# Local attention: the sums of squares in the even units, and q and k of a lane's first tile projected one unit earlier

**Profiler page.** The page is one execution under the profiler, slowest core; times in us unless marked ns, Lnnn a source line. Parts: engine busy times, 40 slices in busy tenths (PEclk is TensorE's granted clock), DMA queues, the critical chain, the costliest instruction groups (busy, mean ns, idle before and its releaser), DMA issues. The chain is left out here.

```text
span 9345.0 us, 154680 instructions
## 1 busy us (share of the span) xinstructions
PE 8015.3 (86%) x54570; PEld 5701.6 (61%) x54586; DVE 6607.5 (71%) x13012; ACT 5609.8 (60%) x9939; POOL 1405.6 (15%) x1289
## 2 busy tenths in 40 slices
PE   6777777999897888888869999578888888879998
PEld 5666665777674444444457777456665666656666
DVE  7999998677566999999953332767664666566776
ACT  6777776777445777777744443255552555427775
POOL 0000000000121000000001111244441344310002
PEclk8888888999998888888879999799999999899999
DMA  1000000000000222122120000000000000000000
GB/s 31 0 0 0 0 0 4 1 0 0 10 0 17 74 74 74 74 74 74 74 83 0 0 0 0 2 7 0 0 0 10 1 0 0 4 7 1 0 0 21
DMA packets 54626, 167.30 MB, mean 18 GB/s; under 512 B 8074, under 2 KB 31200, under 8 KB 37728
## 3 DMA queue, kind: packets, MB, share of 16 engines
q1 hardware_dynamic: 54496, 165.56, 5.0%
HBM read 157.13 MB, written 8.42 MB: 18 GB/s over the span
## 5 line engine op out<-in xcount | busy, mean ns | idle before, releaser
L1968 ACT ACTIVATE l1a_bond<-l1a_bond,l1a_pos 128x512 f32<-128x512 f32 x1024 | 654.3, 712 | 263.2 <-DVE l1a_bond L1709 260.6
L857 ACT ACTIVATE l1f_hT<-l1f_pH,l1f_b 128x512 f32<-128x512 f32 x512 | 351.8, 687 | 503.7 <-PE l1f_pH L776 495.4
L1709 DVE TENSOR_TENSOR l1a_bond<-l1a_a_bond,l1a_b_bond_in 128x2048 f32<-128x2048 f32 x256 | 585.6, 2288 | 33.4 <-DVE l1a_prod L1665 18.5
L395 DVE TENSOR_TENSOR_SCAN l0a_state<-l0a_decay,l0a_drive 128x1024 f32<-128x1024 f32 x256 | 584.3, 2282 | 33.4 <-ACT l0a_decay L581 33.4
L1713 DVE TENSOR_TENSOR l1a_dmg<-l1a_a_dmg,l1a_b_dmg 128x2048 f32<-128x2048 f32 x256 | 584.8, 2284 | 0.0
L711 DVE SCALAR_TENSOR_TENSOR l1f_r<-l1f_pY,l1f_gates,l1f_r 128x128 f32<-128x128 f32 x512 | 144.1, 344 | 622.7 <-PE l1f_pY L784 622.7
L1787 PEld LDWEIGHTS l1a_p<-l1a_prod,ident 128*128 128x128 f32 x4096 | 484.0, 197 | 154.1 <-issue 80.1
L2475 POOL TENSOR_TENSOR l2t_inv<-l2t_n,minus_half 128x16 f32<-128x16 f32 x128 | 420.0, 3281 | 1032.5 <-DVE l2t_n L2380 1032.2
L494 PE MATMUL l0a_pY<-l0a_prod,ident 128*128 128x256 f32 x2048 | 560.6, 423 | 1.1 <-DVE l0a_prod L400 1.1
L1787 PE MATMUL l1a_p<-l1a_prod,ident 128*128 128x128 f32 x4096 | 503.3, 283 | 56.6 <-DVE l1a_prod L1665 47.6
L575 ACT ACTIVATE l0a_dta<-l0a_dt,l0a_floor,l0a_a_neg 128x255 f32<-128x255 f32 x1024 | 528.4, 591 | 3.6 <-DVEq L352 3.6
(11 more groups left out here) (475 smaller groups left out, 19351.3 us busy)
## 6 DMA issues: line engine op xcount, KB each, us to landing
l1a_window<-val_rows SPq DMA_DIRECT2D x128, 1024.0 KB, 4.6
val_rows<-l1a_val SPq DMA_DIRECT2D x32, 128.0 KB, 1.9
out<-rows SPq DMA_DIRECT2D x1, 4096.0 KB, 15.9
l1f_w<-L_ffn_W SPq DMA_DIRECT2D x1, 2048.0 KB
l2t_wqkv<-L_ffn_wqkv SPq DMA_DIRECT2D x2, 768.0 KB, 4.4
l0a_w_conv<-L_attn_conv_w SPq DMA_DIRECT2D x1, 1024.0 KB, 5.1
l0a_pick<-bc_pick SPq DMA_DIRECT2D x1, 1024.0 KB, 6.8
l0f_w<-L_ffn_w SPq DMA_DIRECT2D x1, 1024.0 KB, 6.5
```

The costliest lines, as they stand in the source:

```text
L395: chain.link(eng.tensor_tensor_scan(out=state[k][:, :, :].rearrange("p g s -> p (g s)"), data0=decay[k][:, :, :].rearrange("p g s -> p (g ...
L1709: eng.tensor_tensor(bond[b % RING][:, :, :, :], windows_of(a_bond, b), b_bond_in[:, half, :, :].unsqueeze(1).to_broadcast([P, BATCH, SEQS, ...
L1968: ins = eng.activation(bond[b % RING][:, j, :, :], bond[b % RING][:, j, :, :], ACT.Gelu, bias=pos[:, k:k + 1])
```

**Old kernel.**

| what | value |
|---|---|
| time before, median of 3 | 9345.23 us (9344.56 to 9346.61) |
| the profiled execution's own time | 9346.61 us |
| its span in the profile | 9345.0 us |
| busy TensorE, matmul | 8015.3 us (86%) |
| busy VectorE | 6607.5 us (71%) |
| busy ScalarE | 5609.8 us (60%) |
| busy GpSimd | 1405.6 us (15%) |
| one half of four units: the reciprocal of unit 2 starts at 6605.27 us and, a half later, at 6633.22 us | 27.95 us |
| granted TensorE clock within local attention, 6200 to 6900 us | 1.00 |

**Task.**

```python
h = shift_token(x)
q, k, v = split(h @ wqkv)            # to 8 heads of 64
q = l2norm(q) * qs
k = l2norm(k) * ksc
q, k = rotary_xpos(q, k)             # q * cos * scale + rotate_half(q) * sin * scale; k with 1/scale
o = local_attention(q, k, v)         # each window looks at itself and the one in front, softmax
x = x + o @ wo
```

**Patch.** In unit 3 of a half TensorE now projects q and k of the first tile of the lane that is made in the next half, and ScalarE copies and squares them there, ahead of its copy of o; the projection of v stays in unit 0. On VectorE the sum of squares leaves `parts` (units 1 and 3): tile 0's goes to unit 0, tile 1's to unit 2, each ahead of the `normed` that stands there.

```diff
@@ -2321,6 +2321,10 @@
             return [(3 * t, 0), (3 * t + 1, 1)], 3 * t + 2
+        def next_lane(i, u):
+
+            return i + 1, 0 if u < HALF_U else 1
+
         def tile_no(i, lane, t):
             return i * 4 + (2 * lane + t + 1)
@@ -2371,13 +2375,16 @@
                             ins = eng.tensor_copy(S.xn[lane][:, t, :], S.rows(i, lane, t))
                         ins.then_inc(S.xn_ready, 1)
-                def parts(i, lane, t):
+                def squares(i, lane, t):
                     qk, _ = fills_of(t)
                     eng.wait_ge(fill_copied, fill(i, lane, qk[1][0])[0] + 1)
                     chain.link(eng.tensor_reduce(n2[t][:, :], sq[t][:, :, :].rearrange("p a (h d) -> p (a h) d", h=H),
                                                  AX.X, ALU.add))
                     eng.tensor_scalar(n2[t][:, :], n2[t][:, :], 1e-24, None, ALU.max).then_inc(n2_ready, 1)
+
+                def parts(t):
+
                     q5 = raw[t][:, :, :].rearrange("p a (h s d) -> p a h s d", h=H, s=2)
                     r5 = rotated[t][:, :, :].rearrange("p a (h s d) -> p a h s d", h=H, s=2)
                     for s in range(2):
@@ -2429,11 +2436,14 @@
                         if u % HALF_U == 1 and more:
                             front_second(i + 1, 1 - lane)
                         if u % HALF_U == 0:
+                            if lane == 1 or more:
+                                squares(ahead, lane, 0)
                             normed(i, 1 - lane, 1)
                         elif u % HALF_U == 2 and (lane == 1 or more):
+                            squares(ahead, lane, 1)
                             normed(ahead, lane, 0)
                         elif lane == 1 or more:
-                            parts(ahead, lane, u % HALF_U // 2)
+                            parts(u % HALF_U // 2)
                         if u % 2 == 0 and u >= 2:
                             outputs(u // 2 - 1)
                         if u % 2 == 1 and u >= 5:
@@ -2451,7 +2461,8 @@
                 front_second(0, 0)
                 front_second(0, 1)
                 for t in range(TILES):
-                    parts(0, 0, t)
+                    squares(0, 0, t)
+                    parts(t)
                 normed(0, 0, 0)
                 chain.restart()
                 turn(0, True, None)
@@ -2526,8 +2537,8 @@
                         eng.wait_ge(passed_copied, at - 1)
                     return pT[which]
-                def project(i, lane, t):
-                    qk, vals = fills_of(t)
+                def project_qk(i, lane, t):
+                    qk, _ = fills_of(t)
                     if t == 0:
                         eng.wait_ge(S.xT_ready, S.nth(i, lane))
@@ -2537,7 +2548,9 @@
                             eng.wait_ge(fill_copied, at - 1)
                         eng.matmul(pQ[:, which, :], S.xT[lane][:, t * P:(t + 1) * P],
                                    wqkv[:, a * L2_INNER:(a + 1) * L2_INNER], start=True, stop=True).then_inc(fill_in_psum, 1)
-                    at, which = fill(i, lane, vals)
+
+                def project_v(i, lane, t):
+                    at, which = fill(i, lane, fills_of(t)[1])
                     eng.wait_ge(fill_copied, at - 1)
                     eng.matmul(pQ[:, which, :], S.xT[lane][:, t * P:(t + 1) * P], wqkv[:, 2 * L2_INNER:3 * L2_INNER],
                                start=True, stop=True).then_inc(fill_in_psum, 1)
@@ -2634,7 +2647,11 @@
                             weigh(last, U - 1, place(("prob", 0, 0))[0] - AFTER_LAST)
                         ahead, lane = beside(i, u)
                         if u % HALF_U < 2 and (lane == 1 or more):
-                            project(ahead, lane, u % HALF_U)
+                            if u % HALF_U == 1:
+                                project_qk(ahead, lane, 1)
+                            project_v(ahead, lane, u % HALF_U)
+                        if u % HALF_U == 3 and more:
+                            project_qk(*next_lane(i, u), 0)
                         for what in steps(u, more, left):
                             if what[0] == "qk" and what[3] == 0:
                                 of = i if what[1] == n or what[1] == 1 else i + 1
@@ -2647,10 +2664,12 @@
                                 pass_on(i, more, last, what)
                 rows(0, 0, (0, 0))
-                project(0, 0, 0)
-                project(0, 0, 1)
+                for t in range(TILES):
+                    project_qk(0, 0, t)
+                    project_v(0, 0, t)
                 turn_qk(0, 0, 0, [(1, 1), (2, 0)])
                 rows(0, 1, (3, 1))
+                project_qk(0, 1, 0)
                 scores(0, 0, 2)
                 turn(0, True, None)
                 with eng.Fori(1, S.turns - 1) as i:
@@ -2665,14 +2684,16 @@
             def _(eng):
                 eng.wait_ge(tables_ready, 1)
-                def fills(i, lane, t):
-                    qk, vals = fills_of(t)
+                def fills_qk(i, lane, t):
+                    qk, _ = fills_of(t)
                     for f, a in qk:
                         at, which = fill(i, lane, f)
                         eng.wait_ge(fill_in_psum, at + 1)
                         eng.copy(raw[t][:, a, :], pQ[:, which, :])
                         eng.activation(sq[t][:, a, :], pQ[:, which, :], ACT.Square).then_inc(fill_copied, 1)
-                    at, which = fill(i, lane, vals)
+
+                def fills_v(i, lane, t):
+                    at, which = fill(i, lane, fills_of(t)[1])
                     eng.wait_ge(fill_in_psum, at + 1)
                     eng.copy(v[lane][:, t, :, 0:D], pQ[:, which, :].rearrange("p (h d) -> p h d", h=H))\
                        .then_inc(fill_copied, 1)
@@ -2720,7 +2741,11 @@
                                 eng.copy(probT[u % 2][lo:P, what[2], :], pT[which][lo:P, :]).then_inc(passed_copied, 1)
                         ahead, lane = beside(i, u)
                         if u % HALF_U < 2 and (lane == 1 or more):
-                            fills(ahead, lane, u % HALF_U)
+                            if u % HALF_U == 1:
+                                fills_qk(ahead, lane, 1)
+                            fills_v(ahead, lane, u % HALF_U)
+                        if u % HALF_U == 3 and more:
+                            fills_qk(*next_lane(i, u), 0)
                         for what in now:
                             if what[0] == "qk":
                                 turned(what[1], what[2], what[3], passed(i, more, what))
@@ -2732,11 +2757,13 @@
                                 copy_passed(i, more, what, i)
                 rows(0, (0, 0))
-                fills(0, 0, 0)
-                fills(0, 0, 1)
+                for t in range(TILES):
+                    fills_qk(0, 0, t)
+                    fills_v(0, 0, t)
                 for a in range(2):
                     turned(0, 0, a, (1 + a, 1 - a))
                 rows(1, (3, 1))
+                fills_qk(0, 1, 0)
                 turn(0, True, None)
                 with eng.Fori(1, S.turns - 1) as i:
                     turn(i, True, i - 1)
```

**Outcome.** New time over old: 1.0047, so close to no change.

| | median | ratio to before, 95% interval |
|---|---|---|
| before | 9344.9 us (9343.07 to 9346.61) | |
| after | 9387.58 us (9380.76 to 9396.48) | 1.0047 [1.0035, 1.0059] |

The changed kernel is slower by about 42.7 us. The profiled execution has a span of 9386.2 us.

The account below looks back on a forecast made before the run. TensorE, hardly resting, was taken to bound local attention, not VectorE. Per half 2.40 us later less 2.31 us saved gave 0.09 us, about 6 us over some 63 halves: 9351 us, range 9322 to 9386 us.

Parts of the forecast that it names:

- Net effect of moving the projection of q and k, 0.09 us later per half: Local attention, each half: exponential 2.40 us later less unit 0 shorter by 2.31, about 6 us over some 63 halves.
- a forecast of 2.40: Unit 0's exponential starts five ScalarE steps later, 6616.42 instead of 6614.02 us; the transposes of the probabilities slip equally.
- TensorE does its 1.98 us of projection meanwhile, then idles again: While unit 0's transposes wait for the exponential, TensorE does the moved q and k projection, 1.98 us, then idles again.
- The sums of squares, worth next to nothing: VectorE's sums, wherever they stand, gain next to nothing; their wait for ScalarE's squares falls into idle time, 4.34 us before one reciprocal.
- The way to a slower time that was named: ScalarE's five instructions ahead of unit 0's exponential don't overlap: 3.0 us, 0.7 us lost per half, 44 us, 9389 us.
- the 0.26 for slower: Chance given to a whole-kernel time slower by over 0.2%; within 0.2% had 0.56, faster by over 0.2% had 0.18.

**Why the prediction was wrong.**

**The main cause.** The changed kernel took 9387.58 us instead of 9344.9 because TensorE's clock fell to half, for 3.4 us each time, in 24 of the 58 halves of local attention that were compared (a half is four units of one lane, about 28 us), at 1.50 us each: 36.0 of the 43.6 us by which these halves grew. The falls come with the longer idle of TensorE in unit 0, 0.97 us instead of 0.32 ahead of the transposes that wait for the exponential. With TensorE kept busy in that idle time by repeated matmuls, sixteen in each half, and nothing else altered, the falls were gone and the kernel took 9359.54 us; with the idle time lengthened to 0.79 us in the kernel before by a single ScalarE copy in each half, falls appeared in 19 of 58 halves and it took 9389.21 us.

**Net effect of moving the projection of q and k, 0.09 us later per half: right.** The halves in which the clock did not fall last 28.10 us instead of 27.97, 0.13 us more. Unit 0 lost its projection of q and k, unit 3 gained it, and the exponential of unit 0 came as late as computed, 2.39 us behind ScalarE's first copy against a forecast of 2.40.

**"TensorE does its 1.98 us of projection meanwhile, then idles again": the step that failed.** TensorE does idle again: the old wait of 0.32 us, plus the slip of 2.40, less the 1.98 of projection, gives 0.74 us by the prediction's own numbers, and about 0.97 were measured. But this idle time entered the sum by its length alone, and there the shorter unit 0 made up for it. That it could change the speed of the work behind it was in no term, and the prediction gives no reason for leaving it out; the granted clock of the kernel before was on record, at 1.00. The 0.13 us of length cost 7.5 us; the clock cost 36.

**The sums of squares, worth next to nothing: right.** With them put back in the odd units, and the projection left moved, the kernel took 9394.78 us: putting them back recovered nothing. Their new place did lengthen GpSimd's power from 3.28 to 3.86 us, off the path.

**The way to a slower time that was named, ScalarE taking 0.6 us for each of five instructions, 9389 us: right time, wrong mechanism.** ScalarE's instructions kept starting 0.48 us apart. That its price is nearly the measured time is a coincidence.

**The range, 9322 to 9386 us, and the 0.26 for slower** rested on one mechanism, whose terms were well known; they left no room for a second one. The time fell 1.6 us outside.

The Trainium skill, "TensorE: Matmul & The Clock Gate", section "A second HAM failure mode: psum-queue depth-cycling", tells of another kernel, in which short idles between groups of matmuls made the clock swing between half and full speed. This case agrees: a wait of 0.97 us, with TensorE busy for 1313 of 1500 us within the two stages, was enough in 24 of 58 halves. But waits of 0.78 and 0.83 us elsewhere in each half, before the change and after it, brought no fall. One fall costs 1.2 to 1.5 us here.

**What stays open.** Which halves are hit, and why this wait and not the other two. Halves with the same wait of 0.97 us end at 28.1 or at 29.6 us, but not at random: within a stage a long one comes every second or third half, never two in a row. With the wait at 0.79 us in the kernel before it was every second half from some point on, and with eight matmuls added in each half, which left a wait of 0.51 us, the long halves lay eleven apart and once fifteen. So when the wait comes seems to matter beside its length. That is not shown: no run moves the wait without altering its length.

**What to carry to other kernels.**

Where TensorE bounds a stage at full clock, a new wait of it costs its length and, at times, a stretch at half clock behind it; before a change trades one wait for another, compare each wait of TensorE with the one at the same place before, not only their sum. Here work was moved with little loss of length, but a wait of 0.32 us in each of two places became one of 0.97 us, and that was the loss; waits of 0.78 and 0.83 us elsewhere in the same half had done no harm, so the longest wait alone doesn't tell either. When a kernel gets slower by more than the path says, look first at the granted clock by stretches and at whether the loop's period has two values.

**What was not expected of the hardware.**

- Repeating matmuls whose result is already there made a kernel faster whose busiest engine is TensorE: 9387.58 us without them, 9363.97 with eight and 9359.54 with sixteen in each half.
- At this one place the number of falls goes with the length of the wait, 24 of 58 halves at 0.97 us, 19 at 0.79, 6 at 0.51, none with the wait filled and none at the 0.32 us of the kernel before; but neighbouring halves with equal waits differ, and waits of 0.78 and 0.83 us at two other places of the half brought none.
- GpSimd and VectorE can slow each other. VectorE's addition of 0.28 us, begun at 6639.57 us, 0.16 us after an addition of GpSimd of 2.35 us, ended 0.16 us after it; in the changed kernel all 24 such additions that began beside GpSimd's took 1.4 to 2.5 us. The Trainium skill, "GPSIMD Engine Reference", section "1. Specifications", says that the two share their way into SBUF and collide where VectorE runs a 2-port mode or reads two inputs from SBUF; these rows agree.
- Two inputs from SBUF are not enough for it. After the change GpSimd's power took 3.81 to 3.92 us where it began beside VectorE's multiplication by `inv`, but in the kernel before all 128 ran beside three other multiplications of two tiles in SBUF and took 3.27 to 3.29. What sets them apart is not shown.
